# Recommender kernel: transposes of gathered rows moved to the start of a table's matmuls, low halves made earlier

**Profiler page.** How to read it: one execution, slowest core, us unless ns; L and a number is a source line. 1 busy time by engine, 2 the same in 40 slices (tenths; PEclk the granted TensorE clock), 3 DMA queues, 4 the chain that set the end, 5 groups by cost and what they waited for, 6 DMA issues and landing times.

```text
span 117.4 us, 2597 instructions
## 1 busy us (share of the span) xinstructions
PE 95.7 (82%) x992; PEld 82.4 (70%) x992; DVE 70.1 (60%) x170; ACT 75.2 (64%) x171; POOL 74.5 (63%) x79
## 2 busy tenths in 40 slices
PE   5968499999983999978849497789988919977992
PEld 5956488867843778776749396788786919775990
DVE  5477999899998361509999953910190091297001
ACT  1746999999999453069989927922593293486222
POOL 2377777777777777777777677777777677000000
PEclk9999999999997569999999999999999996799999
DMA  3899787877997112021112112112112112000000
GB/s 91 217 307 409 303 280 163 279 274 219 314 387 247 45 48 67 22 68 49 50 45 73 45 45 67 50 45 67 45 50 67 48 48 68 24 0 0 6 0 3
DMA packets 6675, 13.60 MB, mean 116 GB/s; under 512 B 1923, under 2 KB 2950, under 8 KB 6534
## 3 DMA queue, kind: packets, MB, share of 16 engines
q1 hardware_dynamic: 3782, 8.17, 21.2%
q0 software_dynamic: 2304, 4.72, 13.1%
q10 hardware_dynamic: 576, 0.53, 1.6%
HBM read 13.42 MB, written 0.00 MB: 114 GB/s over the span
## 4 chain that ended last, share of the span: by engine, by line
POOL 58%; issue 19%; PE 13%; ACT 3%; DVE 2%; DMA 2%; POOLq 1%
POOL rows L249 51%; POOL rest_rows L243 7%; PE layer_ps L557 3%; DMA rows<-in_gathered_tables,row_at 2%; PE gram_ps L546 2%; ACT pairs L355 2%; PE gram_ps L668 2%; PE turn_ps L557 2%; DVE pairs L416 2%; POOLq L205 1%; PE turn_ps L519 1%; PE layer_ps L552 1%; ACT hidden_t L369 1%; PE gram_ps L557 1%; DVE features_t L415 1%
## 5 line engine op out<-in xcount | busy, mean ns | idle before, releaser
L249 POOL DMA_INDIRECT rows<-in_gathered_tables,row_at x64 | 65.1, 1017 | 19.5 <-issue 19.5
L466 DVE COPY pairs<-gram_ps 27x128 f32<-27x128 f32 (+3 forms) x76 | 25.3, 333 | 26.4 <-PE gram_ps L546 19.6
L614 PE MATMUL gram_ps<-one_hot,table_hi 128*128 128x512 f32 x64 | 27.6, 432 | 3.4 <-ACT one_hot L301 2.1
L355 ACT COPY pairs<-gram_ps 27x128 f32<-27x128 f32 (+3 forms) x68 | 22.7, 334 | 5.9 <-PE gram_ps L546 2.9
L616 PE MATMUL gram_ps<-one_hot,table_lo 128*128 128x512 f32 x64 | 26.4, 413 | 0.0
L449 DVE TENSOR_SCALAR one_hot<-hot_ids_sb,row_ids 128x512 fp32r<-128x512 int32 x56 | 23.2, 480 | 4.3 <-DMA hot_ids_sb<-in_hot_ids 2.4
L519 PE MATMUL turn_ps<-ident,rows 128*128 128x128 f32 x64 | 10.6, 290 | 10.9 <-DMA rows<-in_gathered_tables,row_at 6.9
L614 PEld LDWEIGHTS gram_ps<-one_hot,table_hi 128*128 128x128 f32 x64 | 13.0, 203 | 7.8 <-ACT one_hot L301 3.6
L546 PE MATMUL gram_ps<-features_t 128*59 128x56 f32 x512 | 16.1, 221 | 2.3 <-issue 1.5
L546 PEld LDWEIGHTS gram_ps<-features_t 128*59 128x59 f32 x512 | 15.0, 136 | 4.0 <-issue 2.5
L519 PEld LDWEIGHTS turn_ps<-ident,rows 128*128 128x128 f32 x64 | 7.3, 145 | 13.4 <-issue 6.0
(11 more groups left out here) (52 smaller groups left out, 90.0 us busy)
## 6 DMA issues: line engine op xcount, KB each, us to landing
table_sb<-in_hot_tables SPq DMA_DIRECT2D x7, 512.0 KB, 5.3
hot_ids_sb<-in_hot_ids SPq DMA_DIRECT2D x8, 256.0 KB, 4.9
rows<-in_gathered_tables,row_at POOLq DMA_INDIRECT x64, 3.2
w_pairs_sb<-in_w_pairs SPq DMA_DIRECT2D x1, 1024.0 KB
table_sb<-in_hot_tables ACTq DMA_DIRECT2D x2, 256.0 KB, 3.9
w_dense_sb<-in_w_dense SPq DMA_DIRECT2D x1, 512.0 KB
w_sb<-in_w SPq DMA_DIRECT2D x1, 512.0 KB
dense_rows<-in_dense SPq DMA_DIRECT2D x1, 256.0 KB, 7.7
```

Source lines behind the costliest of these rows:

```text
L249: pool.indirect_dma_start(rows[:, 2 * n + h, m, :], None, gathered_tables, bass.IndirectOffsetOnAxis(ap=row_at[:, n, at:at + 1], axis=0)). ...
L355: last = act.copy(*pair_block(n, j, k))
L466: last = nc.vector.tensor_copy(*pair_block(n, j, k))
L614: nc.tensor.matmul(hot_bank(n), table_hi[:, n % 3, c * dim:(c + 1) * dim], one_hot[:, i % ring, :], start=(c == 0), stop=False)
```

**Old kernel.**

- device time, median of 3: 118.76 us (118.01 to 118.85)
- the profiled execution: its own time, its span: 119.16 us, 117.4 us
- busy TensorE / VectorE / ScalarE / GpSimd: 95.7 / 70.1 / 75.2 / 74.5 us
- mean granted TensorE clock: 0.956

**Computes.**

```python
e = stack([tbl_f[ids[:, f]] for f in range(26)], axis=1)          # (512, 26, 128)
combined = concatenate([dense[:, None, :], e], axis=1)            # (512, 27, 128)
inter = einsum('bfd,bgd->bfg', combined, combined)[:, iu, ju]     # pairs above the diagonal
h = concatenate([dense, inter, dense], axis=1)                    # (512, 607)
h = maximum(h @ W_top1 + b_top1, 0)                               # 512 wide
h = maximum(h @ W_top2 + b_top2, 0)                               # 256 wide
y = h @ W_top3
```

**Patch.** The turns of the plan are issued ahead of a table's part 0 instead of ahead of its part 6, by a plan with other tables, and VectorE makes the next table's low halves after part 1 instead of after part 4.

```diff
-TURN_EARLY = {2: ("r0",), 3: (0,), 4: (1,), 5: ("r1", 2), 6: (3,), 7: ("r2", 4)}
+TURN_EARLY = {3: ("r0", 0), 4: (1, "r1"), 5: (2,), 6: (3, "r2"), 7: (4,)}
...
-                    if c == (4 if n > 0 else 7) and n + 1 < n_hot:
+                    if c == (1 if n > 0 else 7) and n + 1 < n_hot:
                         low_half(n + 1, 0)
                         low_half(n + 1, 1)
...
-                    if c == HOT_PARTS - 2 and n in TURN_EARLY:
+                    if c == 0 and n in TURN_EARLY:
 
                         pe.wait_ge(dense_copied, 1)
                         for what in TURN_EARLY[n]:
```

**After the run.** The kernel now needs 1.2% more time.

| | before | after |
|---|---|---|
| device time, median of 14 | 118.73 us (118.01 to 119.13) | 121.31 us (119.29 to 122.56) |
| ratio to before | | 1.0116 [1.0077, 1.0156] |
| the profiled execution: time, span | 119.16, 117.4 us | 120.64, 118.8 us |
| table phase ends at | 49.90 us | 58.98 us |
| turn of unit 14 starts at | 96.47 us | 98.37 us |

The ratio is taken over the executions that lie within 1.5% of the fastest of the same kernel, which leaves out 10 of the changed kernel's 14; over all of them the medians stand 2.6 us, or 2.2%, apart. The kernel became slower, as forecast, and the profiled executions differ by 1.4 us where 3.1 were forecast. The changed kernel's times also spread three times as wide (3.3 against 1.1 us).

A forecast was written before the change was run, and what follows sets the result against it. TensorE and ScalarE together bound the table phase; 7.7 us net idling plus 2.6 us of slow matmuls end it about 10 us later. Gather slack absorbs 6.9, so 118.8 + 3.1 = 121.9 us, range 119.0 to 125.5.

The forecast's parts named there:

- 3.1 were forecast: End of the kernel: of the table phase's 10 us lateness, 3.1 us get past the gather waits, giving 121.9 us.
- 11.3 us of gaps: TensorE idle ahead of tables 4 to 7, awaiting ScalarE's placing: some 5, about 3.5, and about 1.3 us twice.
- waits for one-hots that would be gone: Table phase: about 1.2 us of TensorE's waits for one-hots disappear, taken off the 11.3 us of new idling.
- net of 7.7 us: Table phase: 11.3 us of new idling less the old 2.35 us stall and about 1.2 us of one-hot waits.
- The earlier low halves make no difference: Table phase: VectorE's low halves, made earlier, cost or gain nothing, as they wait for ScalarE's banking.
- Waits for gathers absorb 6.9 us: Behind the table phase TensorE waits 6.9 us for gathers on their own clock; this slack absorbs 6.9 of 10 us.
- The slow matmuls twice: Table phase: some 13 matmuls 0.2 us slower cost 2.6 us after the old gap; two longer gaps bring that twice.
- some 10 forecast: End of the table phase: about 10 us later, from 7.7 us net idling and a second stretch of slow matmuls.

**Why the prediction had the direction right and the size wrong.**

**The main cause.** The changed kernel turns rows at the start of a table, and a turn refills a PSUM bank only when its earlier content is placed. ScalarE places it at the end of its round, behind the copy of the last table's result, which waits for that table's last matmul. So TensorE stood 4.38, 3.44, 0.76 and 1.25 us ahead of tables 4 to 7, and the table phase ended 9.1 us later (58.98 against 49.90), 7.2 us of it behind the end of table 3, where the moved turns are. Behind the table phase TensorE had waits for gathered rows, which took up most of that, and 1.4 us reached the end of the profiled execution. With the placing moved ahead of ScalarE's split, the first two gaps were 1.73 and 1.25 us and the time was that of before (ratio 0.9994 [0.9948, 1.0040]).

**"11.3 us of gaps": right in kind, 1.5 too much.** They are 9.83 us. TensorE reached the first at 29.26, 1.9 us later than in the trace before, which makes that gap shorter and nothing faster; with the turns alone moved TensorE came at 26.87 and the gaps summed to 10.8. The forecast took off 1.2 us for waits for one-hots that would be gone; from the end of table 3 on the kernel before shows a single one, of 0.15 us at 34.00. That term was too large by 1.0 us, which hid most of the 1.5 us by which the gaps were too large: that the net of 7.7 us came out near is luck.

**"The earlier low halves make no difference": right.** Alone they gave a ratio of 0.9961 [0.9915, 1.0006].

**"Waits for gathers absorb 6.9 us": right in kind, and too little.** In the profiled executions 9.1 us of lateness left 1.4, so 7.7 were absorbed. The 6.9 us of waits are gone, and when TensorE turns unit 14, the last but one of the gathered units, it is 1.9 us late (98.37 against 96.47): 7.2 are absorbed by then. Behind it the slow stretch of before is gone too: there TensorE had waited 2.36 us for unit 14 and then run at half clock. Busy times and clock from 97 to 102 us, of the kernel before and then of the changed one:

```profile
97.00:102.00 5.00, 5.00 (x54) 4.71 (x54) 0.43 (x2) 1.93 (x6) 2.25 (x3) 0.66 0.16 44
```

```profile
97.00:102.00 5.00, 4.21 (x73) 3.95 (x68) 3.33 (x9) 3.56 (x11) 1.85 (x2) 1.00 0.15 43
```

The granted clock is the third number from the end: 0.66 against 1.00. The same 20 layer matmuls (start of the first to end of the last) took 3.65 us before and 2.40 after, and the pair products and turn behind them gained 0.3 us. Against that stand waits for VectorE's pairs that had been hidden: 1.10 us just there, and 0.95 instead of 0.27 earlier. So from unit 14 on only 0.5 us more was absorbed.

**The slow matmuls twice: this is the step that failed in the traced execution.** The forecast held that both long gaps would be followed by matmuls 0.43 us apart, as the old gap of 2.35 us was, and added 2.6 us to the phase for the second. The trace shows them behind the gap ahead of table 4 (34.6 to 38.6, 8 starts 0.43 us apart, against 11 before) and none behind the 3.44 us gap ahead of table 5. The granted clock was 0.50 for as long as before, from 31.9 to 38.7 us against 36.4 to 43.2, but 1.7 us of it fell on idle time instead of 0.8. So from table 4 on the clock cost no more than before. From the end of table 3 on the phase grew by 7.2 us (22.54 to 29.72). Without the 2.6 us the sum would have been 7.7 late and 0.8 at the end.

The other 1.9 of the 9.1 us lie ahead of the moved turns and were in no term of the forecast: this execution's first table matmul started 0.7 us later (9.71 against 9.02), and it had a slow stretch at 14.8 to 18.2 us. A second slow stretch did come, then, but not behind a new gap. The execution with the turns alone moved also started its first table matmul late (9.81) but had no such stretch, and its table 3 ended at 26.87. Why the clock fell at 14.8 us is open. Term by term, forecast then measured: gaps net 7.7 and 7.2, second slow stretch 2.6 and 0, lateness ahead of the turns 0 and 1.9, absorbed 6.9 and 7.7. That the phase end, 9.1 us late against some 10 forecast, came so near is luck.

**What a single trace hides.** The median of all executions, 121.31 us, lies 2.6 us above that of before, which is near the 3.1 us forecast; no trace shows by which path. The 16 executions with a recorded clock had a mean clock of 0.928 to 0.971; those at 0.928 had spans of 120.7 and 120.8 us, those at 0.971 of 117.5 to 119.5. From the mean clock one can estimate the time at the lower level: (1 - 0.928) x 2 x 120.7, some 17 us, in the slowest, and some 10 us in the traced one (0.957). So in the slower executions the clock likely fell more often, and there the step may have held; no trace of those was taken, and this is not shown. With the gaps filled by throwaway transposes all ten executions stood at 0.985 to 1.0 and took 118.32 to 119.47 us. Two things narrow them at once, the steadier clock and a phase that ended early enough (54.74) for the gather waits to take up what still varied. The kernel before with 60 throwaway transposes in each of two tables has no such waits, and at mean clocks of 0.986 to 1.0 its four executions also lay within 1.0 us. So the clock makes much of the width of the changed kernel's times.

**How the slack works** is shown by the kernel before with throwaway transposes in the table phase: phase end 58.98 gave a span of 118.8 us, the same pair as the changed kernel, and 61.62 gave 121.4. The span is the later of two paths, the gathers' (116.9 to 118.6 us in the traces where TensorE waits for them) and the phase end plus 59.8 us. The forecast rested on this, but took the crossing at 49.9 + 6.9 = 56.8; with the span of the kernel before it is 117.4 - 59.8 = 57.6, and it moves with the gathers' path from one execution to the next.

**What to carry to other kernels.**

Before moving an instruction that reuses a buffer, look at where the releasing engine stands in its own order: the wait costs what lies ahead of the release there, and if part of that depends on the waiting engine's last result, the two engines take turns. If the wait has to stand there, move the release up: here the placing ahead of the split removed the whole loss (ratio 0.9994). Where another path such as a steady stream of gathers sets the end, write the span as the later of the two paths: the same delay is free on one side of the crossing and costs in full on the other, and there the kernel's times also take on what disturbs the delayed path.

**What the runs showed of the hardware.**

How long TensorE stands idle does not alone decide whether its clock falls. Of the gaps in these traces, those of 1.25, 1.56 and 1.73 us had no fall, one of 2.30 none and one of 2.38 a fall, both in the kernel with the low halves alone moved; the 3.44 us gap had none, in both kernels that were traced with it; those of 4.38 and 5.36 us had one. The shortest gap with a fall close behind it was one of 1.76 us, in the changed kernel: work resumed at 14.03 and the granted clock was 0.50 from 14.8 us on. Other gaps of 1.76 to 1.86 us had none. The fall can also come late. In the 2.35 us gap within table 5 of the kernel before the granted clock fell at 36.4 us, still inside the gap, and 11 matmul starts 0.43 us apart followed. In the same kernel with 60 transposes further on, behind the same gap of 2.36 us, TensorE's timeline is:

```profile
36.96 0.66 PE L519 MATMUL turn_ps<-ident,rows 128*128 128x128 f32 x4 [2.36 <-ACT features_t L272]
37.37 0.47 PE L616 MATMUL gram_ps<-one_hot,table_hi 128*128 128x512 f32 x1
37.68 0.39 PE L618 MATMUL gram_ps<-one_hot,table_lo 128*128 128x512 f32 x1
37.91 0.51 PE L616 MATMUL gram_ps<-one_hot,table_hi 128*128 128x512 f32 x1
38.22 0.63 PE L618 MATMUL gram_ps<-one_hot,table_lo 128*128 128x512 f32 x1
```

The first matmuls are 0.23 to 0.31 us apart, and the slow ones begin at about 38 us, 1 us after work resumed. The granted clock was 0.50 for 3.4 us here (38.0 to 41.4) and for 6.8 us in the kernel before (36.4 to 43.2), in two kernels that are alike up to that gap. The Trainium skill, page "TensorE: Matmul & The Clock Gate", section "What's actually happening", calls the count of slow matmuls at a kernel's start run-variable for one and the same kernel; these traces show such a difference further on.

The two spacings go with the two clock levels, 1.2 and 2.4 GHz (granted clock 0.50 and 1.00): 0.43 and 0.23 us for 512 columns. The same page, section "Wait — 56ns, not 53.3ns?", gives 426.7 ns start to start when cold and 215.7 ns when warm at this width; the slow one agrees, the fast one is a little longer here.

With small throwaway transposes (128x128, 0.11 us apart) in place of 4.1 us of idleness the granted clock stayed at 1.00, and the changed kernel's median fell from 121.31 to 119.14 us.
